# Loads as steps between a queue's shuffles, a broadcast table in four parts, and a new order

## The diff under test

The loads that stood ahead of SyncE's list become steps in it: WM (modulation weights), WQ, CS (rotary table), X.1 to X.3, LW, LB and LA (second attention's weights, biases, broadcasts), FZ (first network's weights), XO (`x_own`), WO (`wo`). Only x of row 0, a part of the modulation weights and the key/value weights stay in front. TB is split into MO (write) and TB.0 to TB.3 (read of one quarter each), each with its semaphore. The modulation is held in `table`'s memory instead of in `p_lo`'s and `rcs`'s, and the waits that this sharing asked for go. `x` comes from the host with 2 KB in one piece per partition and row, `wo` with its parts side by side. ScalarE gets a branch that can issue shuffles; the lists of the new `ORDER` have all KD and QD steps on SyncE. All lists are new. VectorE's has 2 rotation halves (before: 8) and 20 low halves of probabilities (before: 15); the counts of GpSimd's move the other way.

```diff
     "DVE": (
-        "LN.0 LN.1 WS.0 MT PK WS.1 HL.0 LN.2 LN.3 K.0 MD.0 KS.0.0 KS.0.1 Q.0 V.0.0 WQ.0 MD.1 V.1.0 B.0.0.0 B.0.0.1 "
-        "WR.0 PM K.1 B.0.1.0 LN.4 B.0.1.1 K.2 KS.2.0 LN.5 KS.2.1 Q.1 B.1.0.0 B.1.0.1 B.1.1.0 B.1.1.1 D.0.0 K.3 "
...
+        "LN.0 MT LN.1 PK WS.0 LN.2 MD.0 MD.1 WS.1 K.0 LN.3 Q.0 V.0.0 WQ.0 V.1.0 K.1 B.0.0.0 B.0.0.1 B.0.1.0 "
+        "B.0.1.1 WR.0 K.2 B.1.0.0 B.1.0.1 L.0.1 PM Q.1 L.0.3 B.1.1.0 B.1.1.1 LN.4 LN.5 K.3 B.2.0.0 B.2.0.1 D.0.0 "
...
     "POOL": (
-        "LN.0 LN.1 LN.2 LN.3 HL.1 QS.0.0 QS.0.1 HL.2 KS.1.1 KS.1.0 WM.0 LN.4 HL.3 L.0.1 L.0.0 L.0.2 L.0.3 QS.1.1 "
...
+        "LN.0 LN.1 HL.0 HL.1 LN.2 KS.0.0 KS.0.1 LN.3 QS.0.1 QS.0.0 HL.2 KS.1.1 KS.1.0 HL.3 WM.0 KS.2.1 KS.2.0 "
...
     "SP": (
-        "X.4 X.5 KD.0.0 KD.0.1 QD.0.0 QD.0.1 TB KD.1.0 KD.1.1 X.6 KD.2.0 X.7 KD.2.1 QD.1.0 QD.1.1 KD.3.0 FL KD.3.1 "
-        "KD.4.0 KD.4.1 QD.2.0 QD.2.1 KD.5.0 KD.5.1 KD.6.0 KD.6.1 QD.3.0 QD.3.1 KD.7.0 KD.7.1 PL FO.1.0 FO.1.1 "
-        "FO.1.2 FO.1.3"
+        "X.1 WM X.2 WQ CS X.3 LW LB FZ KD.0.0 KD.0.1 QD.0.0 QD.0.1 MO X.4 LA KD.1.0 X.5 KD.1.1 TB.0 XO KD.2.0 "
+        "KD.2.1 QD.1.0 QD.1.1 X.6 X.7 FL KD.3.0 KD.3.1 WO KD.4.0 KD.4.1 QD.2.0 QD.2.1 KD.5.0 KD.5.1 TB.1 KD.6.0 "
+        "TB.2 KD.6.1 QD.3.0 QD.3.1 KD.7.0 KD.7.1 PL TB.3 FO.1.0 FO.1.1 FO.1.2 FO.1.3"
...
-        wmod = rcs[:].rearrange("p a s t l -> p (a s t l)")[:, 0:12 * D].rearrange("p (l n) -> p l n", l=2)
-        raw_lo = p_lo[0:B].rearrange("p a k c -> p (a k c)").bitcast(F32)
-        mod8 = raw_lo[:, 0:12 * D].rearrange("p (l c) -> p l c", l=2)
...
+        flat = table[:].rearrange("p n j d -> p (n j d)")
+        wmod = flat[:, 0:12 * D].rearrange("p (l n) -> p l n", l=2)
+        mod8 = flat[0:B, 12 * D:24 * D].rearrange("p (l c) -> p l c", l=2)
...
-            x_in = t["x"].rearrange("b (t p) d -> p b t d", p=128)
-            sp.dma_start(x_all[:, 0, :, :], x_in[:, 0, :, :]).then_inc(ld_xs[0], 16)
+            row = lambda name: t[name].rearrange("(o n) -> o n", o=1)
+            sp.dma_start(x_all[:, 0, :, :], t["x"][:, 0, :, :]).then_inc(ld_xs[0], 16)
...
+                elif kind == "XO":
+                    for h in range(2):
+                        sp.dma_start(x_own[OWN * h:OWN * (h + 1), :, :], t["x"][0:OWN, h::2, 0, :]).then_inc(ld_x, 16)
+                elif kind == "WO":
+                    sp.dma_start(wo[:], t["wo0"]).then_inc(ld_x, 16)
...
+                elif kind in ("KD", "QD"):
+                    shuffled(sp, kind, a)
+                elif kind == "MO":
 
                     sp.wait_ge(mod8_ok, 2)
                     sp.dma_start(scratch, mod8[:, :, :].rearrange("p l c -> p (l c)")).then_inc(mod_out, 16)
+                elif kind == "TB":
+                    n = a[0]
                     sp.wait_ge(mod_out, 16)
                     for h in range(2):
-                        sp.dma_start(table[OWN * h:OWN * (h + 1), :, :, :].rearrange("p n j d -> p n (j d)"),
-                                     scratch.rearrange("(n h) c -> h n c", h=2)[h:h + 1, :, 2 * D:]
-                                     .to_broadcast([OWN, NT, 10 * D])).then_inc(tables_sent, 16)
+                        sp.dma_start(table[OWN * h:OWN * (h + 1), n, :, :].rearrange("p j d -> p (j d)"),
+                                     scratch[2 * n + h:2 * n + h + 1, 2 * D:].to_broadcast([OWN, 10 * D])
+                                     ).then_inc(table_in[n], 16)
...
@@ -709,7 +718,9 @@
...
-                if kind == "CT":
+                if kind in ("KD", "QD"):
+                    shuffled(act, kind, a)
+                elif kind == "CT":
...
@@ -950,7 +961,6 @@
                     r = rope[step]
                     if r == 0:
                         dve.wait_ge(ld_rope, 16)
-                        wait_full(dve, ("MD", 1))
...
@@ -982,8 +992,6 @@
                 elif kind == "L":
                     b, i = a
                     dve.wait_ge(exp_done, 4 * b + i // 2 + 1)
-                    if b == 0:
-                        dve.wait_ge(tables_sent, 32)
...
                     n = a[0]
                     if n == 0:
-                        dve.wait_ge(tables_sent, 32)
                         dve.wait_ge(ld_x, 48)
+                    dve.wait_ge(table_in[n], 32)
...
@@ -1176,8 +1184,6 @@
...
-                    if b == 0:
-                        pool.wait_ge(tables_sent, 32)
```

More of the change, by code:

```diff
@@ L139 @@
 SHARED_KINDS = EARLY_KINDS + ("L",)
+MOVING_KINDS = ("KD", "QD")
 def latest(*counts):
@@ L224, in program @@
         wkv_raw = raw[:, 2048:2560].rearrange("p (s n) -> p s n", s=2)
-        wmod = rcs[:].rearrange("p a s t l -> p (a s t l)")[:, 0:12 * D].rearrange("p (l n) -> p l n", l=2)
-        raw_lo = p_lo[0:B].rearrange("p a k c -> p (a k c)").bitcast(F32)
-        mod8 = raw_lo[:, 0:12 * D].rearrange("p (l c) -> p l c", l=2)
-        sgn, mag = (raw_lo[:, k:k + 2 * D].rearrange("p (u d) -> p u d", u=2) for k in (12 * D, 14 * D))
+        flat = table[:].rearrange("p n j d -> p (n j d)")
+        wmod = flat[:, 0:12 * D].rearrange("p (l n) -> p l n", l=2)
+        mod8 = flat[0:B, 12 * D:24 * D].rearrange("p (l c) -> p l c", l=2)
+        sgn, mag = (flat[0:B, k:k + 2 * D].rearrange("p (u d) -> p u d", u=2) for k in (24 * D, 26 * D))
         f_st, f_mv, f_rs = sb("f_st", [128, NT, 6]), sb("f_mv", [128, NT, 2]), sb("f_rs", [128, NT, 2])
@@ L282, in program @@
         ld_xs = [sem(f"ld_x{b}") for b in range(B)]
-        ready, silu_ok, modT_ok, mod8_ok, mod_out, tables_sent, w_hi_ok, w_lo_ok, picked_ok, pick_ok, blank_ok = (
-            sem(n) for n in "ready silu_ok modT_ok mod8_ok mod_out tables_sent w_hi_ok w_lo_ok picked_ok pick_ok blank_ok".split())
+        ready, silu_ok, modT_ok, mod8_ok, mod_out, w_hi_ok, w_lo_ok, picked_ok, pick_ok, blank_ok = (
+            sem(n) for n in "ready silu_ok modT_ok mod8_ok mod_out w_hi_ok w_lo_ok picked_ok pick_ok blank_ok".split())
         ln_stat, ln_rstd, ln_x = (sem(n) for n in "ln_stat ln_rstd ln_x".split())
@@ L287, in program @@
         rope_hi = sem("rope_hi")
+        table_in = [sem(f"table_in{n}") for n in range(NT)]
         k_in = [[sem(f"k_in{u}_{m}") for m in range(2)] for u in range(NK)]
@@ L372, in early, with shuffled @@
             engine.tensor_tensor(cos_part, cos_part, sin_part, ALU.subtract if i == 0 else ALU.add).then_inc(signal, 1)
+        def shuffled(eng, kind, a):
+            u, m = a
+            turn = rope[kind[0], u] % 2
+            if kind == "KD":
+                from_below(eng, s_done, 4 * (u - NK) + 2 * m + 2)
+            else:
+                from_below(eng, s_done, 4 * (2 * u - 3) + 2 * m + 2)
+            for i in range(2):
+                wait_done(eng, kind[0] + "S", u, i)
+                for r in range(2):
+                    g, rows = 2 * m + r, slice(DH0 * r + 32 * i, DH0 * r + 32 * (i + 1))
+                    turned = rcs[32 * g:32 * (g + 1), turn, 0, i, :]
+                    if kind == "KD":
+                        eng.dma_start(k32[rows, u % NK, m, :], turned).then_inc(k_in[u % NK][m], 16)
+                    else:
+                        eng.dma_start(q32[rows, u % 2, :, 4 * m:4 * m + 4, :].rearrange("p b j e -> p b (j e)"),
+                                      turned.rearrange("p (b c) -> p b c", b=2)).then_inc(q_in[u % 2][m], 16)
@@ L374, in _ @@
         @block.sync
         def _(sp):
-            x_in = t["x"].rearrange("b (t p) d -> p b t d", p=128)
-            sp.dma_start(x_all[:, 0, :, :], x_in[:, 0, :, :]).then_inc(ld_xs[0], 16)
+            row = lambda name: t[name].rearrange("(o n) -> o n", o=1)
+            sp.dma_start(x_all[:, 0, :, :], t["x"][:, 0, :, :]).then_inc(ld_xs[0], 16)
             sp.dma_start(wmod[:, 0, 0:2 * D], t["wmod"][:, 0, 0:2 * D]).then_inc(ld_modT, 16)
             sp.dma_start(wkv_raw, t["wkv0"]).then_inc(ld_wkv, 16)
-            sp.dma_start(x_all[:, 1, :, :], x_in[:, 1, :, :]).then_inc(ld_xs[1], 16)
@@ L381, in _ @@
[L381 to L384, removed]
-            for b in range(2, XB):
-                sp.dma_start(x_all[:, b, :, :], x_in[:, b, :, :]).then_inc(ld_xs[b], 16)
-            for h in range(2):
-                sp.dma_start(x_own[OWN * h:OWN * (h + 1), :, :],
-                             t["x"][h::2, 0:OWN, :].rearrange("n p d -> p n d")).then_inc(ld_x, 16)
@@ L390, in _ @@
-            sp.dma_start(wo[:], t["wo0"].rearrange("(j p) n -> p j n", p=128)).then_inc(ld_x, 16)
             def load_ffn(f):
@@ L397, in load_ffn @@
                 sp.dma_start(f_w[:, 6 * D:FW], t[f"wd{f}"]).then_inc(ld_f, 16)
-            load_ffn(0)
-            row = lambda name: t[name].rearrange("(o n) -> o n", o=1)
-            loads = [(w_q1[:, 0:D], t["wq1T"]), (w_q1n[:], t["wq1"]), (w_kv1[:, 0:D], t["wk1T"]),
-                     (w_kv1[:, D:2 * D], t["wv1T"]), (w_o1[:], t["wo1T"]), (mask[:], t["mask"]),
-                     (bq[:], t["bq1"].rearrange("(p o) -> p o", o=1)), (gb[:], row("gb")), (gw[:], t["gw"]),
```

(71 more changed lines are left out.)

## What the kernel has to compute

```python
mod = (_silu(L0_c) @ L0_wmod).reshape(L0_c.shape[0], 6, 1, -1)
sa, ca, ga, sb, cb, gb = (mod[:, 0], mod[:, 1], mod[:, 2], mod[:, 3], mod[:, 4], mod[:, 5])
ga = (2 * (ga >= 0) - 1) * jnp.maximum(jnp.abs(ga), 0.25)      # gb likewise
h = _layernorm(x, axis=-1) * (1 + ca) + sa
x = x + ga * _L0_attn_ref(h, L0_attn_Wq, L0_attn_Wk, L0_attn_Wv, L0_attn_Wo)
h = _layernorm(x, axis=-1) * (1 + cb) + sb
x = x + gb * _L0_ffn_ref(h, L0_ffn_w_gate, L0_ffn_w_up, L0_ffn_w_down)   # fp4-rounded operands
# the second layer: the same with its own weights; its attention runs over the 8 batch rows
# (16 heads of width 8), with a gated relative bias
```

## The kernel as it stood

| | |
|---|---|
| time, three runs | 274.64, 274.73, 277.24 us (median 274.73) |
| profiled execution, its time | 273.86 us |
| its span, slowest core | 271.9 us |
| spans of the 8 cores | 269.8 to 271.9 us |
| busy: TensorE, VectorE | 231.5 us (85%), 206.1 us (76%) |
| busy: ScalarE, GpSimd | 133.5 us (49%), 133.4 us (49%) |
| chain that ended last | PE 28%, DVE 18%, SPq 17%, DMA 9%, issue 8% |
| `k<-rcs`, 64 DMAs | 2.4 us from issue to landing (median) |
| `table<-modulation`, 2 DMAs | 13.1 us from issue to landing (median) |
| `x_all<-in_x`, 8 DMAs | 5.3 us from issue to landing (median) |

### One profiled run, no edit

How to read it: one execution, slowest core, us unless ns; L and a number is a source line. 1 busy time by engine, 2 the same in 40 slices (tenths; PEclk the granted TensorE clock), 3 DMA queues, 4 the chain that set the end, 5 groups by cost and what they waited for, 6 DMA issues and landing times.

```text
span 271.9 us, 6267 instructions; the slowest of 8 cores (269.8 to 271.9 us)
## 1 busy us (share of the span) xinstructions
PE 231.5 (85%) x2288; PEld 168.5 (62%) x2288; DVE 206.1 (76%) x460; ACT 133.5 (49%) x238; POOL 133.4 (49%) x158
## 2 busy tenths in 40 slices
PE   8996674898999899887999999587989968989674
PEld 5755452375676577465767776475665756967353
DVE  2359978679799998989997988667763665788882
ACT  2552356394768676664368566833253333131330
POOL 3305302949944988829788542132223883501211
PEclk9999799599999999999999999979999979999999
DMA  5983643993350123202231000000000000000001
GB/s 136 304 200 83 185 95 81 227 233 96 85 139 1 32 51 87 70 2 67 64 74 33 2 2 0 2 0 4 0 0 2 1 1 4 0 0 2 1 10 29
DMA packets 17016, 16.38 MB, mean 60 GB/s; under 512 B 2886, under 2 KB 13650, under 8 KB 16986
## 3 DMA queue, kind: packets, MB, share of 16 engines
q1 hardware_dynamic: 16826, 15.91, 23.6%
q10 hardware_dynamic: 160, 0.07, 0.1%
HBM read 9.37 MB, written 0.31 MB: 36 GB/s over the span
## 4 chain that ended last, share of the span: by engine, by line
PE 28%; DVE 18%; SPq 17%; DMA 9%; issue 8%; DVEq 7%; ACT 6%; POOL 4%; ACTq 0%; POOLq 0%
DMA table<-modulation 6%; SPq L440 4%; PE ps_s L572 4%; PE ps_m L615 3%; SPq L410 3%; SPq L429 2%; PE ps_m L607 2%; DVEq L995 2%; DVE nmx L980 2%; PE ps_m L684 2%; POOL probs L1210 2%; PE ps_s L566 2%; DVE f_s L883 2%; DMA q<-rcs 2%; PE ps_m L626 1%
## 5 line engine op out<-in xcount | busy, mean ns | idle before, releaser
L615 PE MATMUL ps_m<-blank 128*128 128x256 f16 x484 | 65.9, 286 | 19.4 <-DVE rcs L966 4.9
L615 PEld LDWEIGHTS ps_m<-blank 128*128 128x128 f16 x484 | 47.0, 102 | 34.5 <-DVE rcs L966 5.8
L356 POOL TENSOR_TENSOR p_lo<-probs 128x512 f16<-128x512 f32 x49 | 51.7, 1074 | 29.9 <-ACT probs L791 26.4
L980 DVE TENSOR_REDUCE nmx<-ps_m 128x2 f32<-128x1024 f32 x32 | 38.0, 1220 | 7.4 <-PE ps_m L543 7.2
L791 ACT ACTIVATE probs<-ps_s 128x1024 f32<-128x1024 f32 x32 | 32.7, 1021 | 15.7 <-PE ps_s L572 15.6
L572 PE MATMUL ps_s<-q,k 64*128 64x256 f32 x256 | 32.9, 376 | 0.0
L966 DVE TENSOR_TENSOR rcs<-ps_m,cossin 128x1024 f32<-128x1024 f32 x24 | 28.2, 1216 | 4.3 <-PE ps_m L474 2.5
L591 PE MATMUL ps_o<-v_hi,probs 128*128 128x65 f16 x256 | 27.4, 198 | 2.8 <-DVE p_lo L356 2.7
L591 PEld LDWEIGHTS ps_o<-v_hi,probs 128*128 128x128 bf16 x256 | 23.8, 100 | 8.6 <-issue 7.6
L592 PE MATMUL ps_o<-v_lo,probs 128*128 128x64 f16 x256 | 27.2, 196 | 0.0
L593 PE MATMUL ps_o<-v_hi,p_lo 128*128 128x65 f16 x256 | 27.2, 197 | 0.0
(11 more groups left out here) (218 smaller groups left out, 499.1 us busy)
## 6 DMA issues: line engine op xcount, KB each, us to landing
k<-rcs SPq DMA_DIRECT2D x64, 64.0 KB, 2.4
table<-modulation SPq DMA_DIRECT2D x2, 1280.0 KB, 13.1
x_all<-in_x SPq DMA_DIRECT2D x8, 256.0 KB, 5.3
q<-rcs SPq DMA_DIRECT2D x32, 64.0 KB, 2.0
cossin<-in_cossin SPq DMA_DIRECT2D x1, 512.0 KB, 9.3
probs<-in_wq SPq DMA_DIRECT2D x1, 512.0 KB, 10.1
wo<-in_wo SPq DMA_DIRECT2D x1, 512.0 KB, 8.7
rcs<-in_wmod SPq DMA_DIRECT2D x1, 384.0 KB, 9.2
```

The lines of the kernel that those rows point to most:

```text
L356: return engine.tensor_tensor(lo, p, p.bitcast(BF16)[:, 1:2 * L:2], ALU.subtract)
L615: nc.tensor.matmul(ps_m[:, passed % 2, 1, 0:256], blank[:, 0:128], blank[:], start=True, stop=True)
L980: nc.vector.tensor_reduce(nmx[:, b % 2, jj, :, m], banks(j), axis=X, op=ALU.max, negate=True).then_inc(emptied(j), 1)
```

## A guess before measuring

The prediction took VectorE and the SyncE queue feeding it as the bounds. Terms of 3.5, 1.5 and some 2.7 us sum to about 7.7 us, so 274.7 us becomes 267.0 us, between 261.0 and 273.0.

## Measured

Change in run time: +2.2%.

The changed kernel took 280.72 us (279.22 to 282.23, four runs) against 274.70 us before: ratio 1.0224, 95% interval 1.0178 to 1.027. It is slower by 6 us.

The account below looks back on a forecast made before the run.

Parts of the forecast that it names:

- lead of 7.7 us: From the start through the first 60 us: earlier start, lighter contention and shorter VectorE waits together save about 7.7 us.
- 3.5 of earlier start: At the kernel's start: fewer and shorter loads ahead bring VectorE's first key product about 3.5 us earlier.
- 1.5 of lighter contention: At the shuffles: the table's four parts press less on them, estimated at 1 to 2 us, counted as 1.5 us.
- 2.7 of shorter waits of VectorE: In the first 60 us: VectorE waits less, some 2.7 us.
- The first key product: On VectorE near the start: it comes at 17 to 18 us, about 3.5 us earlier.
- The first shuffle: On SyncE's queue near the start: it goes out at about 22 us, 6 us earlier.
- VectorE works nearly without a gap, and its work is the same: From the first rotation on: VectorE's work stays the same, with six rotation steps fewer and five low halves more.
- Behind the attention nothing is removed: In the stretch after the attention: the change removes no work there; no saving was counted.
- The strongest way to slower: In several batches: steps between shuffles, x_own's 3.42 us of issuing among them, make keys late, 277 us; slower by over 1%: 0.09.

## Review

### Why the prediction was wrong

The main cause: the change has two halves, and they pull against each other. The new code (loads in longer rows, the modulation in the table's memory, the table in parts) is faster by 1.2%: with the order of the kernel before it took 272.4 us, on a chip where the kernel before took 275.7 us. The new lists of the engines then cost 9.3 us on top. With three local repairs to them (the lists behind the attention put back, one residual addition reading PSUM, one block of blank products cut from 24 to 3) the kernel took 271.2 us, on a chip where the kernel before took 274.4 us: 1.1% faster, where the change as it was is 2.2% slower (280.7 us for 274.7).

**The loads were on the path, and the early lead is real.** The forecast had a lead of 7.7 us: 3.5 of earlier start, 1.5 of lighter contention and 2.7 of shorter waits of VectorE, the last without a row behind it. By 60 us VectorE had done 5.8 us more work. The first exponential came 10.2 us sooner (45.9 for 56.1 us), but some of that is order only. Two of its steps were off. The first key product was put at 17 to 18 us and came at 20.72 (before 21.04): VectorE had to finish the query weights' low half at 18.91 to 20.8 us first. The first shuffle was put at 22 us and went out at 24.44 (before 28.43), a gain of 4.0 us where 6 were counted. So the 3.5 us of earlier start measured 0.3 us at the key product itself; the 1.5 us and the 2.7 us were not measured apart.

**"VectorE works nearly without a gap, and its work is the same", so the 7.7 us were taken off the time whole.** This step failed. It took the middle from the old trace, but the middle had new lists. VectorE's lead in work fell from 6.2 us at 80 us to 3.2 us at 120 us, and it was busy for 211.5 us in place of 206.1 in all. Two things in the new lists were shown by experiment to cost time, a third is read from the trace:

- A residual addition with both inputs in SBUF took 4.53 us while GpSimd ran four operations without a gap; it took 0.70 us in the kernel before, and the same kind of addition takes 0.29 us elsewhere. With one input in PSUM it took 0.29 us, and that alone made the kernel 3.4 us faster by the ratios (278.7 us, on a chip where the kernel before took 275.7). The Trainium skill, page "SBUF — State Buffer", says in the section "SBUF: two separate sides" that of a VectorE operation with two SBUF inputs and a GpSimd operation that reads SBUF the one that starts first holds a shared pair of ports for the whole instruction, and that the other waits. This trace agrees that VectorE waits: an addition of 0.29 us stood 4.2 us, while a reduction from PSUM beside GpSimd kept its 1.22 us. The wait went on over four GpSimd instructions here, and over one in the kernel before; why they differ is open.
- A block of 24 blank products of 2.79 us stood where nothing was to be waited for; cut to 3 it gave 2.3 us between the 21st and the 25th of the attention's 32 exponentials. The two repairs together, made behind the old lists of the last stretch, took the ratio from 1.0099 to 0.9890, 5.7 us.
- The second rotation half of batch row 5 stood on GpSimd behind other work, 8.7 us behind the end of its key product; ScalarE waited 4.98 to 5.46 us for those keys at 108 to 110 us, on all eight cores. It waits as long in the repaired kernels. That share was read from the trace only, not tried.

**"Behind the attention nothing is removed", so nothing was counted there.** This step failed too. The diff gave that stretch new lists as well. From the attention's last exponential to the end it took 95.3 us where it had been 94.2, and 99.1 to 100.1 us on three cores. With the old lists put back there it took 92.1 to 93.9 us on every core, and the kernel took 276.7 us, 3.4 us less by the ratios. On every core time is lost ahead of the last network: its first activation came 16.9 to 17.2 us behind the second attention's last softmax, where the old lists take 11.4 to 11.6 us. The clock is a part of this share only. The granted clock of three cores stood at 0.50 for 13.6 us from 252 us on, with 4 blanks where the old order had 43, and from that activation to the end they took 24.8 to 24.9 us, the other five 22.3 to 22.5: some 2.5 us on the slowest cores. Yet the kernel before, its clock at 1.00 there, took 25.0 us for it (the lists place some work differently around that mark). With 44 blanks put in, this part took 21.7 us on all cores, but they delayed a transpose that ScalarE needed first, and the kernel stayed at 281.8 us.

**The strongest way to slower** was named as late keys from the issues put between shuffles, at 277 us. SyncE was not it: its share of the chain of work that ended last fell from 17% to 3%, and `x_own` took 1.23 us to issue, not 3.42. Keys did come late once, by some 5 us, but behind GpSimd's place for the rotation.

What stays open: the lead at 60 us of the new lists is still not in the end. With the repairs they are at 0.9890 of the kernel before, the old order in the new code at 0.9885: no difference, where the lead would ask for one. A low half that takes 2.9 us for 0.68, as the addition's repair alone shows it, and the late keys are left in them. Which step of the lists behind the attention costs the time ahead of the last network was not tried. Which of the code's three parts brings its 1.2% was not separated.

### What to carry to other kernels

When a diff changes the code and the order of every engine, forecast them as two changes: what a new list does in stretches that the code leaves alone has to be read from the list (blocks of filler, operations with two SBUF inputs beside an unbroken run of GpSimd), and cannot be taken from the old trace. A filler block is right for one timing only; when work ahead of it moves by microseconds, each block is either a delay or a hole, and with eight cores the slowest one pays. Measure a lead by the work that the busiest engine has done, and not by the place of one milestone: here 10 us of milestone were 5.8 us of work.

### What was not expected of the hardware

A 128x128 VectorE addition stood through four GpSimd operations in a row (1.26, 2.03 for two, 1.25 us) and did not get in between them: 4.52 to 4.53 us on each of the 8 cores. In the kernel before, beside a row of four as unbroken (1.04, 2.10, 1.09, 1.27 us), the same addition did get in, behind the one GpSimd operation that ran when it started: 0.70 us on each core. When its second input moved to PSUM, the next operation with two SBUF inputs took over the wait (2.91 us for 0.68).

The eight cores run one program on data of the same size, and yet their clocks parted. In the changed kernel all eight fell to 0.50 between 249 and 257 us, but three of them (1, 4 and 7) stayed there for 13.6 us and the others came back after 3.4 to 6.9 us; the spans differ by 6 us (278.6 against 272.4), part of it gathered earlier. In the kernel before the cores lay within 2.1 us.
